# A two-layer decoder kernel: the request order of the routed experts' weights and rows in experts_0, and GpSimd not drained at five block ends

## What was changed

`edn` (two tiles of 704 KB, the experts' down weights) is requested ahead of `down_of(2)` instead of behind it. Five gathers instead of four are issued at first, and in the loop gather j + 5 comes ahead of scatter j instead of gather j + 4 behind it. VectorE takes the low half of the down weights ahead of the low half of the hidden tile; for tile 0 the order is first half of the hidden tile, down weights, `numbers()`, second half. Ahead of the block's end TensorE runs 26 filler matmuls instead of 20. Five of the six blocks end with `no_gpsimd_drain=True`.

```diff
-        block = ctx.enter_context(nc.Block())
+        block = ctx.enter_context(nc.Block(no_gpsimd_drain=True))
...
-M0_BUSY = 20
+M0_BUSY = 26
...
             rows_to_dram(1)
-            down_of(2)
             for c in range(2):
                 sp.dma_start(edn[c][:, :], src["m0_edn"][c]).then_inc(edn_in, 16)
+            down_of(2)
             for n in range(3, M0_TILES):
                 gate_up_of(n)
                 down_of(n)
...
-            for j in range(M0_RING):
+            for j in range(M0_RING + 1):
                 gather(j)
             pool.wait_ge(numbered, 5)
             for j in range(PAIRS):
+                if j + M0_RING + 1 < PAIRS:
+                    gather(j + M0_RING + 1)
                 scatter(j)
-                if j + M0_RING < PAIRS:
-                    gather(j + M0_RING)
...
-            def h_low(n):
-                for h in range(2):
+            def h_low(n, halves=range(2)):
+                for h in halves:
...
-                h_low(n)
-                if n == 0:
+                    down_low(n)
+                    h_low(n)
+                else:
+                    h_low(0, (0,))
+                    down_low(0)
                     numbers()
-                down_low(n)
-                if n == 0:
+                    h_low(0, (1,))
                     owners()
                     shares()
```

## The computation

```python
def _moe_forward(x):                      # 512 x 256 twice: 1,024 tokens
    shared = (silu(x @ sh_gate_w.T) * (x @ sh_up_w.T)) @ sh_down_w.T     # 704 hidden columns
    probs = softmax(x @ router_weight.T)                                 # 8 experts
    top_v, top_i = top_k(probs, 2); top_v = top_v / top_v.sum(-1)
    for e in range(8):
        gate, up = split(x @ gate_up_proj[e].T)                          # 176 columns each
        out += (silu(gate) * up @ down_proj[e].T) * combine[:, e:e + 1]
    return out + sigmoid(x @ shared_gate_w.T) * shared
```

## Baseline

| | us |
|---|---|
| time, median of 3 runs (1036.22 to 1039.58) | 1039.18 |
| the profiled execution: time | 1039.35 |
| the profiled execution: span | 1037.5 |
| busy PE / DVE / ACT / POOL | 970.4 / 718.8 / 598.5 / 423.0 |

### Profiler output for the unedited kernel

The page is one execution under the profiler, slowest core; times in us unless marked ns, Lnnn a source line. Parts: engine busy times, 40 slices in busy tenths (PEclk is TensorE's granted clock), DMA queues, the critical chain, the costliest instruction groups (busy, mean ns, idle before and its releaser), DMA issues. The chain is left out here.

```text
span 1037.5 us, 20915 instructions
## 1 busy us (share of the span) xinstructions
PE 970.4 (94%) x7038; PEld 799.6 (77%) x7041; DVE 718.8 (69%) x2156; ACT 598.5 (58%) x1515; POOL 423.0 (41%) x412
## 2 busy tenths in 40 slices
PE   8899999999998997969996899999999998989988
PEld 6677778777875655856676689888989887778877
DVE  6777777777765478733248577777877787569994
ACT  2177777777784773421231777778777775334433
POOL 5867676767654002024633443444435341010000
PEclk9999999999999999989998999999999999999999
DMA  5360222022003000652330221010100100001111
GB/s 180 72 206 12 62 53 63 12 62 42 2 1 109 2 2 1 205 141 62 95 100 30 65 89 37 18 38 25 41 15 30 35 11 2 1 1 46 46 32 56
DMA packets 27640, 54.53 MB, mean 53 GB/s; under 512 B 4534, under 2 KB 14902, under 8 KB 25846
## 3 DMA queue, kind: packets, MB, share of 16 engines
q1 hardware_dynamic: 25350, 47.44, 15.9%
q0 software_dynamic: 2208, 6.03, 2.0%
HBM read 38.90 MB, written 6.16 MB: 43 GB/s over the span
## 5 line engine op out<-in xcount | busy, mean ns | idle before, releaser
L525 ACT ACTIVATE sb_a_P<-sb_a_nS,sb_a_nm 128x257 f32<-128x257 f32 x256 | 127.6, 507 | 86.2 <-DVE sb_a_nm L636 85.9
L435 POOL TENSOR_TENSOR sb_a_P<-sb_a_P,sb_a_rec 128x512 f32<-128x512 f32 x128 | 129.3, 1042 | 87.5 <-DVE sb_a_rec L647 87.3
L636 DVE CUSTOM_DVE_ANT_0 sb_a_nS<-a_pS,sb_a_mask,sb_a_nsink 128x256 f32<-128x256 f32 x256 | 109.3, 478 | 38.5 <-PE a_pS L784 38.5
L2227 ACT ACTIVATE sb_a_t<-a_pp,sb_a_w 64x512 f32<-64x512 f32 x128 | 87.5, 684 | 15.2 <-PE a_pp L144 5.9
L2299 DVE SCALAR_TENSOR_TENSOR sb_a_t<-a_pp,sb_a_w,sb_a_cs 128x512 f32<-128x512 f32 x64 | 47.7, 746 | 58.3 <-ACT sb_a_t L2227 58.3
L2151 POOL TENSOR_TENSOR sb_a_qT<-sb_a_t 128x512 f32<-128x512 f32 x32 | 41.3, 1290 | 110.4 <-DVE sb_a_t L2302 110.4
L144 PE MATMUL a_pp<-sb_x_high,sb_a_w_low 128*128 128x512 f32 x184 | 78.4, 426 | 7.2 <-DVE sb_a_P L591 4.2
L144 PE MATMUL a_pp<-sb_x_high,sb_a_w_high 128*128 128x512 f32 x184 | 73.1, 397 | 0.0
L144 PE MATMUL a_pp<-sb_x_low,sb_a_w_high 128*128 128x512 f32 x184 | 72.8, 396 | 0.0
L534 ACT COPY sb_xn<-a_pT 128x512 f32<-128x512 f32 x128 | 68.0, 583 | 1.9 <-PE a_pT L798 1.9
L798 PE MATMUL a_pT<-sb_ident,sb_a_P 128*128 128x128 f32 x512 | 68.2, 276 | 0.3 <-ACT sb_xn L534 0.3
(11 more groups left out here) (463 smaller groups left out, 2900.2 us busy)
## 6 DMA issues: line engine op xcount, KB each, us to landing
sb_a_kr<-sb_a_kall SPq DMA_DIRECT2D x28, 256.0 KB, 4.3
sb_f_w<-f_w SPq DMA_DIRECT2D x12, 384.0 KB, 3.0
sb_a_w<-a_w SPq DMA_DIRECT2D x16, 257.0 KB, 2.6
sb_m_egu<-m_egu SPq DMA_DIRECT2D x2, 1408.0 KB, 10.7
sb_a_w<-a_w SPq DMA_DIRECT2D x8, 259.0 KB, 2.7
sb_a_wo<-a_wo SPq DMA_DIRECT2D x8, 256.0 KB, 2.7
sb_a_wv<-a_wv SPq DMA_DIRECT2D x8, 256.0 KB, 2.7
sb_a_wo<-a_wo SPq DMA_DIRECT2D x16, 128.0 KB, 2.0
```

Source lines behind the costliest of these rows:

```text
L435: nc.gpsimd.tensor_tensor(part, part, rec[b % 2][:, h, :].rearrange("p (q o) -> p q o", o=1) .to_broadcast([P, 2, S]), ALU.mult).then_inc( ...
L525: out = nc.scalar.activation(Pm[b % 2][:, h, qt, 0:S + 1], nS[:, h, qt, 0:S + 1], ACT.Exp, bias=nm[b % 2][:, h, qt:qt + 1], scale=-1.0, ac ...
L636: out = nc.vector.tensor_tensor_reduce(nS[:, h, qt, 0:S], pS[h][:, qt * S:(qt + 1) * S], wmask[:, qt, :], -1.0, nsink[par][:, h:h + 1], AL ...
L2227: out = nc.scalar.activation(t2[n][a, :, :].rearrange("p b s -> p (b s)"), pp[n][b, :], ACT.Identity, bias=bias[b])
```

## Forecast, written ahead of the run

TensorE was taken to bound the kernel. Savings of 8.7 + 1.7 + 5.5 + 3, about 19 us in series, turn 1039.2 into 1020 us, 8 times in 10 between 1012 and 1027.

## On the chip

The kernel now needs 1.7% less time.

The changed kernel took 1020.49 us (median of 4 runs, 1019.21 to 1021.97) against 1038.27 us for the kernel before, over four runs as well: ratio 0.9831, 95% interval 0.9808 to 0.9854, or 17.8 us. Timed a second time it took 1019.49 us against 1038.57 (ratio 0.9817, 0.9794 to 0.9840), 19.1 us. The span of the profiled execution went from 1037.5 to 1018.3 us, by 19.2.

A forecast was written before the change was run, and what follows sets the result against it.

The forecast's parts named there:

- TensorE's wait ahead of the first turn of gathered rows: In experts_0, TensorE waits for tile 2's hidden product because tile 3's gate weights come late; nearly all 8.7 us should go.
- the low clock behind it: Over the 24 us behind the stall the clock was 0.93; TensorE should no longer lose about 1.7 us.
- waits in the loop over pairs: TensorE waits 4.8 and 2.1 us for gathered rows, possibly overlapping; gathers five ahead should remove 5 to 6 us.
- the block ends: Without the drain, 2 us off VectorE's 4.0 us wait at this block's end, 1 us at the four others together.
- The mechanism given for this step: In experts_0, down weights requested right behind the row stores land before the VectorE wait ends, so tile 3's gate weights come early.
- The feared price: Each of 12 scatters comes about 2.6 us later, VectorE waits for result buffers: about 1051 us; slower given chance 0.02.
- The low half of the down weights taken sooner: First down product about 1.4 us earlier, but the next gate product waits for VectorE's same sum of work: counted as nothing.

## Afterwards

### Why the prediction was right in its sum, and where its terms were off

The forecast was 1020 us, 19 us below the 1039.2 us known then, from four terms: 8.7 us for TensorE's wait ahead of the first turn of gathered rows, 1.7 us for the low clock behind it, 5.5 us for waits in the loop over pairs, 3 us for the block ends. Measured were 1020.49 us, and 1019.49 in a second timing.

- **The main cause is the request of the experts' down weights ahead of the wait that holds back SyncE's list of requests.** Before, tile 3's gate weights were asked for behind 1.4 MB of down weights and ScalarE waited 11.5 us for them, with its SiLU of tile 2 behind that wait; so TensorE stood still for 8.7 us and then worked at a clock of 0.50 for its first 2 us (458 to 460 us; 0.93 over the next 24 us). After, ScalarE waits 0.3 us, and TensorE has no wait for tile 2's product. With this one request put back the kernel took 1026.2 us against 1019.5, and the stretch from SyncE's first row store of experts_0 to ScalarE's SiLU of the first pair of routed slots grew by 8.84 us. That is less than the 10.72 us by which the whole change shortened the stretch; the other 1.9 us no run takes apart, and by estimate up to 1.4 us of it may be the list of requests released sooner by the low half of the down weights (24.11 us after the first row store in place of 25.55).
- The mechanism given for this step was that the gate weights stood behind the 1.4 MB in one queue and would come early once these were moved; that is half of it. With the 1.4 MB behind tile 3's gate weights the kernel took 1022.9 us: the gate weights were in time, but gathers took 7.2 us to land in place of 3.6, and TensorE waited 3.1 us for rows. The stretch to the first pair splits into about 4.1 us for the place in the queue and 4.8 us for moving the 1.4 MB while the DMA engines stood idle. The Trainium skill, page "DMA: Bandwidth & Descriptors", section "Queues, rings and completion order", says that each DMA engine takes the descriptors of one ring in order and takes turns between queues; by that rule the gate weights stand behind the 1.4 MB of their own queue, and GpSimd's gathers, from another queue, share with it. The traces agree: the gate weights took 14.1 us to land behind the 1.4 MB and 3.6 us ahead of them, and gathers took 7.2 us beside the 1.4 MB in place of 3.6. That the 1.4 MB would land before VectorE releases the list isn't shown: the release came at 439.4 us, and the DMA engines were still at a share of 0.67 from 438 to 440 us.
- The clock term: the clock over the 24 us behind the wait was 0.93 before and 1.00 after. Wait and clock together were put at 10.4 us, and the stretch shrank by 10.72 us; so near a match is partly luck, as the request alone accounts for 8.84.
- The loop over pairs, 5 to 6 us from waits of 4.8 and 2.1 us that overlap: it shrank by 6.01 us, the steps that took 5.84 to 6.76 us now take 4.97. With the order of gathers and scatters alone put back TensorE's waits for rows were 4.9 and 2.0 us again and the kernel took 1024.3 us. The feared price, VectorE waiting for result buffers because scatters come behind gathers, didn't come: its waits ahead of those writes fell from 21.1 to 15.0 us and are all for TensorE.
- **The step that missed is the block ends**: 2 us were given to this end and 1 us to the four others together. VectorE's gap at this end fell by 3.29 us, and the stretch behind it, to ScalarE's first rotary product, by 1.46; the four others gave nothing, their waits are the same to 0.1 us. With the drain put back at this end alone the gap was 3.68 us in place of 0.69, and the kernel took 1021.9 us. Why only this end pays no run takes apart: GpSimd works to within 0.5 us of the end there and ends 2.3 to 16.8 us early at the others, and it is the only block in which it issues DMAs. How much of the 1.46 us is due to the six more filler matmuls wasn't tried; the same stretch ran from 8.33 to 9.82 us among six executions without this drain.
- The low half of the down weights taken sooner was counted as nothing, and with the request moved that is right. With that order put back the kernel took 1018.7 us against 1019.5: the wait only moves, 1.6 us ahead of the down product or 1.3 us ahead of the next gate product.
- Of the 21.9 us gained where the change acts, 2.7 us don't appear in the span, which fell by 19.2 us: the parts ahead of experts_0 and behind the start of attention_1 took 1.1 and 1.6 us longer in that execution. The forecast left no term for that, and its 19 us met the measured 17.8 and 19.1 partly by luck: the terms, 18.9 against 21.9 in the trace, added up too low.

### What to carry to other kernels

An in-order list of requests is read for what stands behind each wait: a large load whose buffer is free goes ahead of the first wait, into the stretch in which the DMA engines are idle, and never between a wait and a small load that is needed soon. In a loop where one engine issues both loads and stores, the load of a later step goes ahead of the store of this one, as long as a buffer comes free for it in time; here GpSimd waited 3.1 us in all for one, and a smaller ring wasn't tried. The drain of GpSimd at a block's end is priced end by end, by the gap that its trace shows: here one of five paid.

### What the runs showed of the hardware that was not expected

- The same program ran one stretch of TensorE at a granted clock of 1.00 in one execution and 0.57 in another (9.53 to 13.53 us behind the first row store of experts_0), at a cost of 1.41 us. Other such stretches lay elsewhere: 0.83 from 50 to 60 us in the one execution, 0.84 from 890 to 900 us in the other. For differences under 2 us, traces are compared stretch by stretch with the clock beside them.
- The two requests of the experts' down weights took SyncE 6.86 us to issue when the DMA engines were busy (a share of 0.99 to 1.03 from 422 to 428 us), and 0.99 us before, when those had just been idle (0.04 from 438 to 440 us). Nothing stood behind them in a hurry here.
- Gathers of 128 rows took 3.6 us to land (median of 12), and 7.2 us beside 1.4 MB from another queue.
